# One layer of attention and experts: norm-first Wo stage, rows of two experts side by side, and the last stage inside the experts' program

## The edit

In the Wo stage, VectorE normalises block b before it places block b-1, and marks b-1 only after it has chosen for b. The residual add moves from VectorE to GpSimd. TensorE's table runs three blocks behind, after 3 heads, the turn after 6 instead of 7, and the logits after 8 instead of 9. At the end of the stage GpSimd writes five of the last block's one-hots and VectorE three. The experts have two buffers of turned rows, and expert 1 is turned in the middle of expert 0's gate matmuls. Expert 63 adds to the even sum, behind expert 62. The last stage is part of the experts' program; it reads the odd sum once expert 61 has been added, reads the even sum in eight pieces, and splits its adds between VectorE and GpSimd and its norms between ScalarE (15 of 16 blocks) and VectorE (one).

```diff
# stage_route, tensor
-            TURN, ROUTE, TABLE, SUM = 7, 9, 12, 14
+            TABLE, TURN, ROUTE, SUM = 3, 6, 8, 14
...
-                    project(b, k, range(TURN), not after)
+                    project(b, k, range(TABLE), not after)
+                    if tables[k]:
+                        table(b - 3)
+                    project(b, k, range(TABLE, TURN), not after)
                     if after:
                         turn(b - 1, 1 - k, first)
...
             turn(NB - 1, 1, False)
+            table(NB - 3)
             logits(NB - 1, False)
+            sums(NB - 1)
             table(NB - 2)
-            sums(NB - 1)
             table(NB - 1, last=True)
# stage_route, vector
                 for k in range(2):
                     b = i * 2 + k
-                    after = not (first and k == 0)
-                    if after:
+                    normalise(b, k, i, first)
+                    if not (first and k == 0):
                         place(b - 1, 1 - k, first)
-                    normalise(b, k, i, first)
-                    if not (end and k == 1):
-                        residual(b + 1, 1 - k, i + k)
-                    if after:
-                        mark(b - 1, first)
                     if last:
                         weights_lo(dve, b)
                     choose(b, k, i, first)
+                    if not (first and k == 0):
+                        mark(b - 1, first)
...
+            normalise(NB - 1, 1, NB // 2 - 1, False)
+            place(NB - 2, 0, False)
+            mark(NB - 2, his=range(TOPK // 2), done=False)
+            choose(NB - 1, 1, NB // 2 - 1, False)
+            mark(NB - 2, his=range(TOPK // 2, TOPK))
             place(NB - 1, 1, False)
-            mark(NB - 1, False)
+            mark(NB - 1, los=range(POOL_LOS, TOPK))
# stage_route, gpsimd
+            def residual(b, k, n, early):
+                wait_alone(pool, passed, xr_in[k], n * 16 + 16)
+                if not early:
+                    wait_alone(pool, passed, normed, b - 1)
+                nc.gpsimd.tensor_tensor(xb[k][:], xr[k][:], bo_b[:], ALU.add).then_inc(biased, 1)
...
             def step(i, first):
+                residual(i * 2 + 1, 1, i, first)
+                mark(i * 2, first)
+                residual(i * 2 + 2, 0, i + 1, False)
+                mark(i * 2 + 1, False)
# stage_experts
             turn(0)
-            gate_up(0)
+            gate_up(0, range(1))
             turn(1)
+            gate_up(0, range(1, 3))
...
                     act.wait_ge(turned, e * CH + c + 1)
-                    if e >= 1:
-                        act.wait_ge(gated, e)
-                    nc.scalar.copy(xT[HI][:, :, c * P:(c + 1) * P], tp[c][:]).then_inc(x_hi, 1)
+                    if e >= 2:
+                        act.wait_ge(gated, e - 1)
+                    nc.scalar.copy(xT[e % 2][HI][:, :, c * P:(c + 1) * P], tp[c][:]).then_inc(x_hi, 1)
...
+                if e == E - 1:
+                    pool.wait_ge(added[0], 16 * CH * (E // 2))
                 for c in range(CH):
                     nc.gpsimd.indirect_dma_start(
-                        out=sum_d[k], out_offset=bass.IndirectOffsetOnAxis(ap=tokT[:, e, c:c + 1], axis=0),
+                        out=sum_d[k if e < E - 1 else 0], out_offset=bass.IndirectOffsetOnAxis(ap=tokT[:, e, c:c + 1], axis=0),
                         in_=y[k][c][:], in_offset=None, compute_op=ALU.add).then_inc(added[k], 16)
# stage_finish, sync (after)
+        sp.wait_ge(added[1], 16 * CH * (E // 2 - 1))
+        for g in range(0, NG, 4):
+            sp.dma_start(blocks(odd, g, 4), rows(sum_d[1], g, 4)).then_inc(odd_in, 16)
+        for k in range(2):
+            sp.wait_ge(added[k], 16 * CH * (E // 2))
+        for g in range(NG):
+            sp.dma_start(blocks(even, g), rows(sum_d[0], g)).then_inc(even_in[g], 16)
# stage_finish, vector, one group of two blocks (after); GpSimd adds block b + 1
+            link(nc.vector.tensor_tensor(total[:, b, :], even[:, b, :], odd[:, b, :], ALU.add))
+            link(nc.vector.bn_stats(st[:, b, :], total[:, b, :]))
+            nc.vector.bn_aggr(mv[:, b, :], st[:, b, :]).then_inc(var_ready, 1)
+            dve.wait_ge(joined, g + 1)
+            link(nc.vector.bn_stats(st[:, b + 1, :], total[:, b + 1, :]))
+            nc.vector.bn_aggr(mv[:, b + 1, :], st[:, b + 1, :]).then_inc(var_ready, 1)
```

More of the change, by code:

```diff
@@ L14 @@
+import itertools
 from contextlib import ExitStack
@@ L909, in stage_route @@
         PARTS = 4
+        POOL_LOS = 5
         ident, tokT = own.ident, own.tokT
@@ L1030, in project @@
                         mm = nc.tensor.matmul(acc[k][:], a, w, start=(n == 0 and m == 0), stop=(n == H - 1 and m == 2))
-                if n == H - 1:
+                if heads and heads[-1] == H - 1:
                     mm.then_inc(projected, 1)
@@ L1071, in tensor, with step @@
             nc.tensor.matmul(tabs[:], hi_hot[:, 0, :], hi_hot[:, 0, :], start=True, stop=False)
-            def step(i, first):
+            def step(i, first, tables):
                 for k in range(2):
@@ L1080, in step @@
                     after = not (first and k == 0)
-                    project(b, k, range(TURN), not after)
+                    project(b, k, range(TABLE), not after)
+                    if tables[k]:
+                        table(b - 3)
+                    project(b, k, range(TABLE, TURN), not after)
                     if after:
                         turn(b - 1, 1 - k, first)
-                    project(b, k, range(TURN, H // 2), not after)
-                    pe.wait_ge(ot_in[k][1], i * 16 + 16)
-                    project(b, k, range(H // 2, ROUTE), not after)
+                    project(b, k, range(TURN, ROUTE), not after)
                     if after:
                         logits(b - 1, first)
[L1089 to L1092, removed]
+                    pe.wait_ge(ot_in[k][1], i * 16 + 16)
+                    project(b, k, range(ROUTE, SUM), not after)
                     if after:
@@ L1095, in step @@
                     project(b, k, range(SUM, H), not after)
-            loop(pe, NB // 2, step)
+            step(0, True, (False, False))
+            step(1, False, (False, True))
+            with pe.Fori(2, NB // 2) as i:
+                step(i, False, (True, True))
             turn(NB - 1, 1, False)
+            table(NB - 3)
             logits(NB - 1, False)
+            sums(NB - 1)
             table(NB - 2)
-            sums(NB - 1)
             table(NB - 1, last=True)
@@ L1207, in place @@
                 link(nc.vector.tensor_scalar(upper[:], pos[:], float(P), None, ALU.is_ge))
-                link(nc.vector.tensor_scalar(number[:], number[:], float(P), None, ALU.add))
                 if not early:
                     dve.wait_ge(lo_ready, b)
+                link(nc.vector.tensor_scalar(number[:], number[:], float(P), None, ALU.add))
                 nc.vector.scalar_tensor_tensor(lo[:], upper[:], -float(P), pos[:], ALU.mult, ALU.add)
@@ L1219, in mark, with step @@
                     dve.wait_ge(tabled, b)
-                for n in range(TOPK):
+                for n in los:
+                    nc.vector.tensor_scalar(lo_hot[:, n, :], iota_lo[:], lo[:, n:n + 1], None, ALU.is_equal)
+                for n in his:
                     ins = nc.vector.tensor_scalar(hi_hot[:, n, :], iota_lo[:], hi[:, n:n + 1], number[:], ALU.is_equal,
                                                   ALU.mult)
-                ins.then_inc(hi_ready, 1)
-            def step(i, first, last=False, end=False):
+                if done:
+                    ins.then_inc(hi_ready, 1)
+            def step(i, first, last=False):
                 for k in range(2):
                     b = i * 2 + k
-                    after = not (first and k == 0)
-                    if after:
+                    normalise(b, k, i, first)
+                    if not (first and k == 0):
                         place(b - 1, 1 - k, first)
-                    normalise(b, k, i, first)
-                    if not (end and k == 1):
-                        residual(b + 1, 1 - k, i + k)
-                    if after:
-                        mark(b - 1, first)
                     if last:
@@ L1244, in vector @@
             step(NB // 2 - 2, False, last=True)
-            step(NB // 2 - 1, False, last=True, end=True)
+            normalise(NB - 2, 0, NB // 2 - 1, False)
+            place(NB - 3, 1, False)
+            weights_lo(dve, NB - 2)
+            choose(NB - 2, 0, NB // 2 - 1, False)
+            mark(NB - 3)
+            normalise(NB - 1, 1, NB // 2 - 1, False)
[3 more added lines that the diff above has]
+            mark(NB - 2, his=range(TOPK // 2, TOPK))
             place(NB - 1, 1, False)
-            mark(NB - 1, False)
+            mark(NB - 1, los=range(POOL_LOS, TOPK))
             dve.wait_ge(tabled, NB)
@@ L1261, in gpsimd, with mark, stage_experts @@
```

(170 more changed lines are left out.)

13 lines of the change are left out of this document (5 added, 8 removed).

## The computation

```python
x = _layernorm(x + attention(x))            # attention ends in: out @ Wo + bo
# experts
logits = x @ router_weight.T
topw, topi = top_k(softmax(logits), 8);  topw = topw / sum(topw)
pos = running count of the expert over the flat list of choices   # place in the expert's 256 rows
xe  = zeros(64, 256, 512).at[topi, pos].set(x)
g, u = split(xe @ gate_up_proj)
ye  = (silu(g) * u) @ down_proj
y   = sum over the 8 choices of topw * ye[topi, pos]
x = _layernorm(x + y)
```

## Where the time went without the edit

| what | before |
|---|---|
| device time, median of 3 | 2172.72 us (2172.68 to 2173.92) |
| the profiled execution's own time | 2173.07 us |
| its span | 2171.2 us |
| TensorE busy, share of the span | 2041.8 us, 94% |
| VectorE busy | 1676.6 us, 77% |
| GpSimd busy | 814.7 us, 38% |
| Wo stage, first to last projection matmul | 1374.2 to 1590.0 us |
| row lists of the experts ready | 1612.7 us |
| last expert's result written by VectorE | 2115.7 us |
| granted clock of TensorE, 1600 to 1650 us | 0.69 |

### One profiled run, no edit

How to read it: one execution, slowest core, us unless ns; L and a number is a source line. 1 busy time by engine, 2 the same in 40 slices (tenths; PEclk the granted TensorE clock), 3 DMA queues, 4 the chain that set the end, 5 groups by cost and what they waited for, 6 DMA issues and landing times. The chain is left out here.

```text
span 2171.2 us, 41298 instructions
## 1 busy us (share of the span) xinstructions
PE 2041.8 (94%) x13409; PEld 1807.8 (83%) x13409; DVE 1676.6 (77%) x3503; ACT 1362.0 (63%) x2735; POOL 814.7 (38%) x792
## 2 busy tenths in 40 slices
PE   7999989999999999999999999899959999999990
PEld 6888878898888988899888899777748999999980
DVE  5899987877778777787767877577757888888874
ACT  3677766766667666676566766322317787877761
POOL 1000023333233323333323332133336777777760
PEclk9999999999999999999999999999969999999995
DMA  7558553110530105201062000767637999999997
GB/s 244 185 213 289 210 213 121 47 61 21 181 107 26 59 21 196 92 26 64 17 239 87 26 25 21 272 233 276 233 103 225 295 300 302 298 294 296 298 220 246
DMA packets 140169, 362.60 MB, mean 167 GB/s; under 512 B 16208, under 2 KB 33232, under 8 KB 135376
## 3 DMA queue, kind: packets, MB, share of 16 engines
q1 hardware_dynamic: 111312, 292.09, 37.9%
q0 software_dynamic: 28672, 68.17, 13.3%
HBM read 224.27 MB, written 135.94 MB: 166 GB/s over the span
## 5 line engine op out<-in xcount | busy, mean ns | idle before, releaser
L653 PE MATMUL p_S<-p_kT,p_q 128*128 128x512 f32 (+3 forms) x1920 | 474.5, 377 | 13.1 <-ACT p_prob L731 12.0
L653 PEld LDWEIGHTS p_S<-p_kT,p_q 128*128 128x128 f32 x1920 | 324.6, 190 | 61.9 <-ACT p_prob L731 17.4
L842 POOL TENSOR_SCALAR p_prob<-p_prob,p_inv 128x128 f32<-128x128 f32 (+7 forms) x256 | 191.5, 748 | 453.5 <-DVE p_inv L791 453.5
L842 POOL TENSOR_SCALAR p_prob<-p_prob,p_inv,p_part 128x1024 f32<-128x1024 f32 x128 | 153.1, 1196 | 495.2 <-DVE p_inv L796 495.2
L665 PE MATMUL p_TP<-p_ident,p_prob 128*128 128x128 f32 x2176 | 303.8, 274 | 1.8 <-DVE p_pT1l L802 1.8
L780 DVE TENSOR_REDUCE p_nmax<-p_S 128x1 f32<-128x1024 f32 (+7 forms) x256 | 252.0, 984 | 23.0 <-PE p_S L653 21.9
L665 PEld LDWEIGHTS p_TP<-p_ident,p_prob 128*128 128x128 f32 x2176 | 245.7, 141 | 25.9 <-DVE p_pT1l L802 5.6
L740 ACT CAST p_pT0h<-p_TP 128x512 fp32r<-128x512 f32 (+3 forms) x320 | 155.1, 526 | 150.0 <-PE p_TP L665 148.9
L740 ACT CAST p_pT1h<-p_TP 128x512 fp32r<-128x512 f32 (+3 forms) x320 | 154.8, 526 | 145.9 <-PE p_TP L665 145.7
L1629 POOL DMA_INDIRECT sum_scratch<-p_y,p_tokT x128 | 212.1, 1657 | 47.2 <-issue 38.1
L688 PE MATMUL p_O<-p_pT1h,p_v 128*128 128x256 f32 x1088 | 225.9, 292 | 4.1 <-DVE p_pT0l L802 4.1
(11 more groups left out here) (221 smaller groups left out, 4510.1 us busy)
## 6 DMA issues: line engine op xcount, KB each, us to landing
p_w_raw<-in_gu SPq DMA_DIRECT2D x64, 768.0 KB
qk_scratch<-p_qout SPq DMA_DIRECT2D x80, 512.0 KB, 2.7
p_q<-qk_scratch SPq DMA_DIRECT2D x16, 2048.0 KB, 8.9
o_scratch<-p_oT SPq DMA_DIRECT2D x128, 256.0 KB, 2.1
p_ot<-o_scratch SPq DMA_DIRECT2D x32, 1024.0 KB, 7.1
p_w_raw<-in_gu SPq DMA_DIRECT2D x64, 256.0 KB
v_scratch<-p_vout SPq DMA_DIRECT2D x16, 512.0 KB, 3.2
p_t_raw<-in_dn SPq DMA_DIRECT2D x32, 256.0 KB
```

Of the source, the lines that this page charges most:

```text
L653: mm = nc.tensor.matmul(out, x, y, start=(n == 0), stop=(n == 2))
L842: nc.gpsimd.tensor_scalar(prob[k][:, cols], prob[k][:, cols], inv[:, k:k + 1], scale, ALU.mult, ALU.mult).then_inc(normed, 1)
```

## Timing with the edit

Change in run time: -0.45%.

The changed kernel takes 2162.61 us (median of 5 runs, 2161.97 to 2164.66) where the kernel before takes 2173.37 us beside it: 10.8 us less, a ratio of 0.9955 with a 95% interval of 0.9944 to 0.9965. It is faster, but by little more than half of the forecast.

The account below looks back on a forecast made before the run. The prediction took TensorE as always at work in the Wo stage, held up once per block by VectorE's normalised rows. It summed 2172.7 - 7 - 1.5 - 2.5 - 8 = 2153.7 and said 2155 us, range 2148 to 2163.

Parts of the forecast that it names:

- Wo stage, forecast 7 us: Wo stage: normalising before placing should remove TensorE's wait of 0.6 us per block, about 7 us over the stage.
- the sign of a slower kernel: Wo stage: a 3 us residual add on GpSimd would set 15 us a block, about 2181 us; slower had chance 0.03.
- The size of that wait: Wo stage: TensorE's turn waits 13.8 us over 15 waits, 5.4 after the last block, so 0.6 us per block.
- Behind the last block, forecast 1.5 us: After the last Wo block: norm some 1.4 us sooner, three of eight one-hots to VectorE, part given back; 1.5 us.
- Start of the experts, forecast 2.5 us: Expert 1's start: of a 3.37 us wait, turned rows and table load pass during expert 0 with two buffers; 2.5 us.
- Steady experts, forecast no change: Steady experts: TensorE has no gaps there, so the second buffer brings nothing.
- The end, forecast 8 us: Last stage: odd read overlaps the last experts, VectorE's 25 us stay, last store half as large; 8 us.
- a first add 8 us sooner: Last stage: VectorE's first add expected near 2131, against 2139.19 before, with the even read near 2128.
- the smaller last store: End of the last stage: the last store is half as large; no separate size given.
- The collision of the odd read with expert 62's adds: Last experts: the odd read will slow expert 62's landing, which expert 63's two adds must follow; no separate size given.

## Review

### Why the prediction was right and wrong

The direction was right, and the size wrong: the forecast was 2155 us, 18 us less, and the time is 2162.6 us, 10.8 us less, at the upper edge of the range of 2148 to 2163. The main cause of the gain is the early read of the odd sum: when it is put off until all adds have landed, with expert 63 still behind expert 62, the kernel takes 2169.2 us, a ratio to the kernel before of 0.9986 instead of 0.9955. The main cause of what is missing is the residual add's move to GpSimd: put back on VectorE, with all else as changed, it gives 2157.5 us, a ratio of 0.9932, some 5 us less than the change.

- **Wo stage, forecast 7 us, measured 1.9 us from the first block's turn to the last's. This is the step that failed.** The forecast took the norm-first order as the gain and looked at the residual add on GpSimd only as time on GpSimd's list ("it still fits, barely"). It fits there, and the sign of a slower kernel that was named, an add of 3 us, did not come: it takes 1.29 us. What was not seen is that it stops VectorE: beside the add one of VectorE's eight one-hots of a block takes up to 1456 ns instead of 339, so that the eight take 3.39 us instead of 2.32. VectorE lost 1.07 us a block to be spared 0.69 us. It had become the pace of the stage: the norm stands first in its list but starts only when these one-hots end. With the add back on VectorE the stage gained 5.5 us, and with half of the one-hots left out 6.1 us; in both the steady blocks take 13.04 us, TensorE's own time. So of the 5.1 us that are missing here the move took 3.6.
- The Trainium skill bears on this in "SBUF — State Buffer", section "Who interferes with whom": VectorE and GpSimd share a pair of SBUF ports, which one instruction holds to its end while the other engine is fully blocked, and VectorE's tensor_scalar may be of the kind that needs it. The trace agrees for the add: the one-hot that falls beside it ends some 0.1 us behind it. Beside GpSimd's own one-hots, 0.60 us each, the trace shows delays and no full block: VectorE's longest one-hot was 405 ns in the kernel before, and its norm took 663 ns (median) there where it takes 547 ns with none beside it.
- **The size of that wait was also read too high.** The forecast counted 0.6 us a block from TensorE's weight load, which sat idle 13.8 us over 15 waits. The matmul engine itself waited 7.3 us over 12, 5.0 of it once behind the last block. Its blocks took 13.41 us before and take 13.04 us without any wait, so 0.37 us a block was there to be had, 5.5 us over the stage where 7 were forecast. The weight load runs ahead of the matmuls, and its idle time is only in part lost time.
- **Behind the last block, forecast 1.5 us, measured 0.2 us.** The last norm was to start sooner; it starts 1.8 us after the last projection matmul ends, no sooner than before (1.6 us), because of the same one-hots. What GpSimd saves in one-hots (3.13 us instead of 4.70) is given back by the work for the block before that now stands ahead: VectorE's last placing ends 11.9 us after the last turn instead of 10.4.
- **Start of the experts, forecast 2.5 us, measured 1.8 us, and for the most part not by the way that was forecast.** TensorE's wait ahead of expert 1 was to shrink by 2.5 us, as expert 1's turned rows and a table load would pass during expert 0. It went from 3.37 us to 2.76. The rows are turned in time, but the table load (1.28 us) still begins behind expert 0's last gate matmuls. Most of the 1.8 us is TensorE's clock: behind the wait of 3.37 us it fell, to a granted 0.75 and 0.82 in two stretches of 4 us, in part at its lower level of 1.2 GHz, and from expert 1's first matmul to the turn of expert 2 it took 5.87 us; behind the wait of 2.76 us it stayed at 1.00 (2.4 GHz), and that took 4.39 us. That the sum comes near the forecast is luck. The two buffers alone give 2170.9 us (ratio 0.9988), but with them alone the clock fell although the wait was 2.76 us as well. What keeps it up in the changed kernel is open.
- **Steady experts, forecast no change, measured 1.4 us lost.** Most of the loss is one stall of 1.67 us near 1955 us in the profiled execution. With the two buffers alone the lead is kept, and two kernels that differ from the changed one only in when the odd sum is read take 476.2 and 476.3 us there, as before; the kernel with the end alone changed, whose steady experts have the code of before, lost as much (477.8 us). So the loss belongs to that execution and not to the change; it may be part of why the spans differ by 9.2 us and the medians by 10.8. What causes the stall is open.
- **The end, forecast 8 us, measured 7.0 us,** but in other parts, so that the sum is near is luck. Forecast was a first add 8 us sooner; the smaller last store was named, and nothing was counted for it. The collision of the odd read with expert 62's adds was foreseen and its size was not: the landing takes 9.58 us instead of 5.2, and expert 63 waits for it, so the first add is only 3.4 us nearer to the last expert's result. Behind it the pieces bring 3.6 us: the last results are written 24.5 us after the first add instead of 25.9, and the smaller last store ends 3.9 us after them instead of 6.1.
- The Trainium skill's "DMA: Bandwidth & Descriptors", section "Queues, rings and completion order", has each DMA engine take turns, packet by packet, among the queues that have work. The landings fit that, without showing the turns: an expert's last add, on one queue, takes 5.14 to 5.28 us alone and 9.34 to 9.58 us beside the 4 MB read on the other.

### What to carry to other kernels

Before moving an instruction from a busy engine to an idle one, look at what the busy engine runs beside it: an add of 1.29 us on GpSimd cost VectorE 1.07 us, more than the 0.69 us that it took on VectorE itself. Read what a wait costs from the engine that does the work, not from the one that prepares it, and compare with the pace that this engine reaches when nothing holds it: against 13.8 us of waits of the weight load, 5.5 us could be gained. When a stretch behind a wait gets shorter, look at the granted clock before putting it down to the wait: here the wait gave 0.6 us and the clock 1.5. A transfer started early is worth having even if it slows another on the path, as long as it saves more than it costs: with the odd sum read last, the first piece of the even sum landed 14.01 us after it was asked for instead of 3.59, and the early read cost one landing 4.4 us.

### What the runs showed of the hardware that was not expected

- GpSimd's add of two tensors, 128x512, stops a VectorE tensor_scalar of 128x128 that falls beside it (1456 ns instead of 339), while beside GpSimd's tensor_scalar of 128x128 it took at most 405 ns in the kernel before, 478 with the add back on VectorE, and 687 in the kernel with half of the one-hots. Which property of the add makes the difference was not tried.
- GpSimd's one-hots get longer too: in most blocks of the kernel before, the two that have VectorE's norm and residual add beside them take 787 and 945 ns, and the others 0.60 us.
- Every trace has one or two stalls of TensorE of 0.3 to 1.7 us between 1860 and 1990 us, deep in the steady experts, that the profile puts down to no other engine ("issue"): the turns of two experts, 7.5 to 7.8 us apart otherwise, are 8.65 us apart in the kernel before and 9.39 us in the changed one. The changed kernel's, in the timeline:

```profile
1955.73 0.47 PE L1442 MATMUL p_py<-p_w0h,p_h0l 128*128 128x512 f32 x1 [1.67 <-issue]
```
